# Feed forward inside the attention loop, and numerators with sums of exps in one matmul per head

### Which function is being tuned?

```python
xn = layernorm(x)                              # x: 2 x 8192 x 1024, float32
# attention, 16 heads of 64; keys and values from a strided depthwise convolution (4096 rows)
q  = xn @ q_w.T + q_b
xd = conv1d(xn, conv_w, stride=2, pad=1, groups=C) + conv_b
k, v = xd @ k_w.T + k_b, xd @ v_w.T + v_b
att = softmax(q k^T / 8);  a = (att @ v) @ out_w.T + out_b
# feed forward with ternary weights, hidden size 4096
def ternary_linear(x, w):
    alpha = mean(abs(w)); w_t = sign(w) * (abs(w) > 0.5 * alpha)
    rms = sqrt(sum(x * x, -1)) / sqrt(d)
    return (x / (rms + 1e-8)) @ w_t.T
f = ternary_linear(gelu(ternary_linear(xn, w_up)), w_down)
y = x + a + f
```

### What was edited?

The sums of exps no longer have matmuls of their own. Values are stored with 64 columns of ones between the two heads of a pair (192 columns per 128 keys), so that one 128-column matmul per head gives numerators in one half of the partitions and sums in the other; both banks are copied by VectorE at the end of a block, and the reciprocal runs in two halves. Two steps form a cycle (512 cycles). When a cycle has feed-forward work, TensorE takes the scores of two steps, the values of two steps, and then a number of feed-forward matmuls that a schedule (`lay_out`, computed as the kernel is built) fixes in advance. Absolute sums and ternary tiles move to the front of the attention, up to one tile a cycle. Up groups are copied from PSUM to a stage by VectorE, and ScalarE takes one GELU of 128x2048 for four groups, between exps. What down gives, with x and the bias added, is stored to HBM scratch; after the attention only the output projection and its addition remain.

```diff
+JOB_AT = []
+for _j in range(2 * NTERN):
+    JOB_AT.append(1 + 8 * _j // 5 if _j < NTERN + 8 else JOB_AT[-1] + 1)
+WORK = [("thr", 0, 0, 1), ("thr", 0, 1, 1), ("r1", 0, 0, NB)]
+for _u in range(NOWN):
+    WORK += [("up", _u, fc, G) for fc in range(FG)]
+    WORK += [("dn0", _u, 0, FG - 1), ("ss", _u, 0, QSUB), ("dn", _u, 0, 1)]
+    for _i in range(1, 8):
+        if _i == 4 and _u + 1 < NOWN:
+            WORK.append(("r1", _u + 1, 0, NB))
+        WORK.append(("dn", _u, _i, FG))
+GROUPS = [w[:3] for w in WORK if w[0] != "dn0"]
+GR = {w: r for r, w in enumerate(GROUPS)}
+
+
+def lay_out(rate):
+
+
+    made, end, squares = [0] * NCYC, {}, {}
+    wait_sq, pos, done, credit, burst = [], 0, 0, 0.0, {}
+    for c in range(NCYC):
+        for _ in range(1 if c % CPB < 3 or c < JOB_AT[-1] else 2):
+            if wait_sq and wait_sq[0][0] <= c:
+                squares[wait_sq.pop(0)[1:]] = c
+        credit = min(credit + rate, rate + 1.0)
+        left = burst.get(c, 12 if c % CPB == CPB - 1 else int(credit))
+        while left and pos < len(WORK):
+            kind, u, i, mm = WORK[pos]
+            if kind == "thr":
+                ready = JOB_AT[32 * i + 31] + 1
+            elif kind == "r1":
+                ready = 4
+            elif kind == "up" and u == 0:
+                ready = JOB_AT[NTERN + 8 * (i // 8) + 7] + 1
+            elif kind == "dn0" and u == 0:
+                ready = JOB_AT[-1] + 1
+            elif kind == "ss":
+                last = (u, FG - 1)
+                ready = squares[last] + 1 if last in squares else NCYC
+            else:
+                ready = 0
+            if c < ready:
+                break
+            n = min(left, mm - done)
+            made[c] += n
+            done, left, credit = done + n, left - n, credit - n
+            if done == mm:
+                if kind != "dn0":
+                    end[kind, u, i] = c
+                if kind == "up" and i % BAT == BAT - 1:
+                    burst[c + 2] = 22
+                    wait_sq += [(c + 3, u, f) for f in range(i - BAT + 1, i + 1)]
+                pos, done = pos + 1, 0
+        credit = max(credit, 0.0)
+    return (made, end, squares) if pos == len(WORK) else None
+
+
+MADE, END, SQUARES = next(x for x in (lay_out(2.0 + 0.1 * k) for k in range(100)) if x)
...
+        def exps(n):
             s.wait_ge(p_qk, n + 1)
             if n >= NPT:
+                s.wait_ge(p_av, n - NPT + 1)
             s.activation(PTW[n % NPT][:, :], pW[n % 2][:, :], AF.Exp, bias=0.0, scale=SCALE).then_inc(a_e, 1)
+        def gelus(u, b):
+            k = u * NBAT + b
+            s.wait_ge(v_f, GR["up", u, b * BAT + BAT - 1] + 1)
+            s.activation(hT[:, b * BAT * QTS:(b + 1) * BAT * QTS], stage[k % 2][:, :], AF.Gelu).then_inc(a_g, 1)
...
+        exps(0)
+        exps(1)
+        for c in range(NCYC + 2):
+            for n in (2 * c + 2, 2 * c + 3):
+                if n < NBLK * KVG:
+                    exps(n)
+            for u in range(NOWN):
+                for b in range(NBAT):
+                    if c == END["up", u, b * BAT + BAT - 1] + 1:
+                        gelus(u, b)
...
+        def ternary(j):
+            b, jj = j % 2, j - NTERN
+            wi, it = job_tile(j)
+            if wi == 0:
+                c = (it // 4) * F + (it % 4) * WT
+                dst = wup8[:, c:c + WT]
+            else:
+                dst = wdn8[:, it * WT:(it + 1) * WT]
+            v.wait_ge(d_tl[b], 16 * (j // 2 + 1))
+            if jj == 0:
+                v.wait_ge(v_thr, 2)
+            else:
+                v.wait_ge(v_tern, jj)
+            v.tensor_scalar(tb[:, :], twb[b][:, :], nthr_t[wi][:, 0:1], None, ALU.is_lt).then_inc(v_cmp, 1)
+            v.wait_ge(v_cmp, jj + 1)
+            v.scalar_tensor_tensor(dst, twb[b][:, :], thr_t[wi][:, 0:1], tb[:, :],
+                                   ALU.is_gt, ALU.subtract, saturate=False).then_inc(v_tern, 1)
...
+            v.tensor_copy(denb[0:64, :], pAV[0][64:128, 0:QTS])
+            v.tensor_copy(rawb[0:64, :], pAV[0][0:64, 0:QTS]).then_inc(v_lo, 1)
+            v.tensor_copy(denb[64:128, :], pAV[1][0:64, 0:QTS])
+            v.tensor_copy(rawb[64:128, :], pAV[1][64:128, 0:QTS]).then_inc(v_hi, 1)
+
+        def norm_half(blk, h):
+            v.wait_ge(v_lo, blk + 1)
+            v.wait_ge(v_hi, blk + 1)
+            v.reciprocal(denb[:, h * 256:h * 256 + 256], denb[:, h * 256:h * 256 + 256]).then_inc(v_rcp, 1)
...
+                v.tensor_mul(hsq[:, :], h, h).then_inc(v_sq, 1)
+                v.wait_ge(v_sq, n - u)
+                v.tensor_add(hacc[:, :], hacc[:, :], hsq[:, :]).then_inc(v_acc, 1)
...
+            elif kind == "up":
+                k = u * NBAT + i // BAT
+                if k >= 2:
+                    v.wait_ge(a_g, k - 1)
+                v.tensor_copy(stage[k % 2][:, (i % BAT) * QTS:(i % BAT + 1) * QTS],
+                              bank[:, 0:QTS]).then_inc(v_f, 1)
...
+        for c in range(NCYC):
+            blk = c // CPB - 1
+            if c % CPB < 2 and blk >= 0:
+                norm_half(blk, c % CPB)
+            elif c % CPB == 2 and blk >= 0:
+                norm_out(blk)
+            for j in range(2 * NTERN):
+                if JOB_AT[j] == c:
+                    if j < NTERN:
+                        abs_sum(j)
+                    else:
+                        ternary(j)
+            for u in range(NOWN):
+                if c == (2 if u == 0 else END["dn", u - 1, 2]):
+                    diagonals(u)
+                for h in range(4):
+                    if c == END["r1", u, 0] + 1 + h:
+                        scale_rows(u, (2 * h, 2 * h + 1))
+            for (u, fc), at in SQUARES.items():
+                if at == c:
+                    square(u, fc)
+            if c % CPB == CPB - 1:
+                norm_copies(blk + 1)
+            for kind, u, i in GROUPS:
+                if c == (END["ss", u, 0] + 2 if (kind, i) == ("dn", 0) else END[kind, u, i]):
+                    read_group(kind, u, i)
...
+            c = kc * VW
+            for hd in heads:
+                if kc == 0 and blk >= 1:
+                    t.wait_ge((v_lo, v_hi)[hd], blk)
+                ins = t.matmul(pAV[hd][:, 0:QTS], vg[(blk // NQT) % 2][:, c + hd * 64:c + hd * 64 + 128],
+                               PTW[n % NPT][:, hd * 512:hd * 512 + QTS], start=(kc == 0), stop=(kc == KVG - 1))
+            if hd == 1:
+                ins.then_inc(p_av, 1)
...
+            def bank(kind, u, i):
+                r = GR[kind, u, i]
+                if r >= 2:
+                    t.wait_ge(v_f, r - 1)
+                return pF[r % 2]
...
+                for fc in range(FG):
+                    b = bank("up", u, fc)
+                    if fc == 0:
+                        t.wait_ge(v_xf, G * (u + 1))
+                    if u == 0:
+                        t.wait_ge(v_tern, 8 * (fc // 8 + 1))
+                    for dc in range(G):
+                        ins = t.matmul(b[:, 0:QTS], wup8[:, dc * F + fc * 128:dc * F + fc * 128 + 128],
+                                       xf[:, dc * QTS:(dc + 1) * QTS], start=(dc == 0), stop=(dc == G - 1))
+                        if dc == G - 1:
+                            ins.then_inc(p_f, 1)
+                        yield
...
+        work = feed_forward()
+        for c in range(NCYC):
+            n = 2 * c
+            more = n + 2 < NBLK * KVG
+            if more:
                 scores(n + 2)
-            values(n)
-            if n % 2 == 1:
-                exp_sums(n)
...
+            if MADE[c] or c % CPB == 0:
+                if more:
+                    scores(n + 3)
+                if c % CPB == 0:
+                    for hd in range(2):
+                        values(n, [hd])
+                        values(n + 1, [hd])
+                else:
+                    values(n)
+                    values(n + 1)
             else:
+                values(n)
+                if more:
+                    scores(n + 3)
+                values(n + 1)
+            for _ in range(MADE[c]):
```

More of the change, by code:

```diff
@@ L37 @@
 NBLK = G * NQT
+VW = 192
+KVW = KV + KVG * VW
+NCYC = NBLK * KVG // 2
+CPB = KVG // 2
+BAT = 4
+NBAT = FG // BAT
 def w_tile(w, width, it):
@@ L68 @@
 KUSE = "".join(2 * kn[0] for kn in KST)
+JOB_AT = []
+for _j in range(2 * NTERN):
+    JOB_AT.append(1 + 8 * _j // 5 if _j < NTERN + 8 else JOB_AT[-1] + 1)
+UP_TILE = [(t % 8) * 4 + t // 8 for t in range(32)]
+WORK = [("thr", 0, 0, 1), ("thr", 0, 1, 1), ("r1", 0, 0, NB)]
[6 more added lines that the diff above has]
+        WORK.append(("dn", _u, _i, FG))
@@ L132, in build_nc @@
     kst = [sb(f"kst{i}", [128, 4 * 512], BF16, scope_f) for i in range(3)]
-    vst = [sb(f"vst{i}", [128, 2 * D], BF16, scope_f) for i in range(3)]
+    vst = [sb(f"vst{i}", [128, G * 2 * VW], BF16, scope_f) for i in range(3)]
     cacc = [sb(f"cacc{i}", [128, CKV], F32, scope_f) for i in range(3)]
@@ L154, in build_nc @@
```

(200 more changed lines are left out.)

392 lines of the change are left out of this document (150 added, 242 removed).

### What did one profiled run look like?

How to read it: one execution, slowest core, us unless ns; L and a number is a source line. 1 busy time by engine, 2 the same in 40 slices (tenths; PEclk the granted TensorE clock), 3 DMA queues, 4 the chain that set the end, 5 groups by cost and what they waited for, 6 DMA issues and landing times.

```text
span 1902.4 us, 30816 instructions; the slowest of 8 cores (1883.1 to 1902.4 us)
## 1 busy us (share of the span) xinstructions
PE 1770.5 (93%) x10400; PEld 689.4 (36%) x10400; DVE 871.6 (46%) x1039; ACT 1264.0 (66%) x1500; POOL 102.1 (5%) x105
## 2 busy tenths in 40 slices
PE   3699999998889999999999999999999999999998
PEld 2344444432222322223222222222244444444443
DVE  5675877304235343332534444453565182471641
ACT  2565766468889999999999999999941030120210
POOL 1010112100000000000000000000020010200200
PEclk9888899999999999999999999999999999999999
DMA  9964451343142251422423224222240210201101
GB/s 234 248 227 144 156 189 56 125 153 111 45 117 81 61 158 51 125 67 66 140 72 113 76 68 123 90 65 70 68 89 1 78 34 23 89 1 55 35 1 45
DMA packets 85471, 178.23 MB, mean 94 GB/s; under 512 B 37957, under 2 KB 53317, under 8 KB 82506
## 3 DMA queue, kind: packets, MB, share of 16 engines
q1 hardware_dynamic: 68986, 138.51, 24.4%
q0 software_dynamic: 12112, 33.56, 6.3%
q10 hardware_dynamic: 4224, 4.19, 0.7%
HBM read 151.08 MB, written 33.55 MB: 97 GB/s over the span
## 4 chain that ended last, share of the span: by engine, by line
PE 72%; ACT 13%; issue 6%; DVE 4%; DMA 3%; SPq 1%; ACTq 0%; DVEq 0%; POOLq 0%
PE pw L929 12%; ACT owT_sb L530 12%; PE pw L1047 12%; PE pw L1019 12%; PE pw L940 11%; PE pw L952 6%; PE pw L889 5%; PE pw L875 5%; PE pw L1030 3%; PE pw L863 2%; PE pw L979 2%; DMA twb<-wupT 2%; PE pt L843 2%; DVE stat L569 1%; DMA xbuf<-x_rot 1%
## 5 line engine op out<-in xcount | busy, mean ns | idle before, releaser
L530 ACT ACTIVATE owT_sb<-pw 128x1024 bf16<-128x1024 f32 x1024 | 947.1, 1058 | 37.4 <-PE pw L931 36.0
L929 PE MATMUL pw<-owT_sb,hT 64*128 64x512 bf16 x1024 | 390.0, 381 | 56.1 <-ACT owT_sb L530 8.7
L940 PE MATMUL pw<-owT_sb,hT 128*64 128x512 bf16 x1024 | 413.7, 404 | 0.4 <-ACT owT_sb L530 0.4
L942 PE MATMUL pw<-owT_sb,hT 128*64 128x512 bf16 x1024 | 413.7, 404 | 0.0
L931 PE MATMUL pw<-owT_sb,hT 64*128 64x512 bf16 x1024 | 397.0, 388 | 0.0
L1019 PE MATMUL pw<-xf,wup 128*128 128x512 bf16 x1024 | 221.7, 379 | 0.0
L1047 PE MATMUL pw<-wdn,hT 128*128 128x512 fp8e4 x1024 | 221.7, 379 | 0.0
L952 PE MATMUL pw<-owT_sb,ones_bf 128*32 128x512 bf16 x2048 | 205.0, 390 | 11.9 <-DVE denb L717 11.8
L929 PEld LDWEIGHTS pw<-owT_sb,hT 64*128 64x128 bf16 x1024 | 94.4, 92 | 326.9 <-issue 326.5
L940 PEld LDWEIGHTS pw<-owT_sb,hT 128*64 128x64 bf16 x1024 | 108.7, 106 | 233.4 <-issue 233.4
L536 ACT ACTIVATE hT<-pw 128x512 bf16<-128x512 f32 x128 | 76.1, 598 | 135.3 <-PE pw L1019 135.3
(11 more groups left out here) (98 smaller groups left out, 1550.7 us busy)
## 6 DMA issues: line engine op xcount, KB each, us to landing
twb<-wupT SPq DMA_DIRECT2D x64, 512.0 KB, 4.0
twb<-wdnT SPq DMA_DIRECT2D x64, 512.0 KB, 4.3
xbuf<-x_rot SPq DMA_DIRECT2D x15, 2048.0 KB, 12.5
kt_sc<-kst POOLq DMA_DIRECT2D x16, 512.0 KB, 4.0
vp_sc<-vst POOLq DMA_DIRECT2D x16, 512.0 KB, 3.8
xo<-x_rot SPq DMA_DIRECT2D x16, 512.0 KB, 3.8
y<-xo POOLq DMA_DIRECT2D x16, 512.0 KB, 2.9
hT<-kt_sc SPq DMA_DIRECT2D x7, 1024.0 KB, 5.8
```

The source lines that it names most:

```text
L530: s.activation(PTW[n % NPT][:, :], pW[n % 2][:, :], AF.Exp, bias=0.0, scale=SCALE).then_inc(a_e, 1)
L929: t.matmul(pW[n % 2][:, 0:QTS], k_tile[0:64, kc * 128:(kc + 1) * 128], q_tile[0:64, col:col + QTS], start=True, stop=True)
L940: t.matmul(pNum[blk % 2][0:64, 0:QTS], v_tile[:, kc * 128:kc * 128 + 64], PTW[n % NPT][:, 0:QTS], start=(kc == 0), stop=(kc == KVG - 1))
L942: t.matmul(pNum[blk % 2][64:128, 0:QTS], v_tile[:, kc * 128 + 64:kc * 128 + 128], PTW[n % NPT][:, 512:512 + QTS], start=(kc == 0), stop=(k ...
```

### How long did it take before?

| What | Value |
|---|---|
| Median of 3 runs | 1899.04 us (1896.38 to 1902.08) |
| The profiled execution: its time, the span of its slowest core | 1903.98 us, 1902.4 us |
| TensorE, ScalarE, VectorE busy over the span | 93%, 66%, 46% |
| Window 700 to 1000 us (attention): TensorE, ScalarE, VectorE busy; clock | 282.59, 293.87, 113.66 us; 1.00 |
| Window 1550 to 1900 us (feed forward): the same | 345.77, 53.98, 145.91 us; 1.00 |
| Last exps in the chain of waits end; the first up matmul starts | 1388.23 us; 1391.69 us |
| 64 output projection matmuls of one unit in the chain | 13.81 us |
| GELU of 128x512, x128 | 598 ns |
| VectorE: copy of a 128x512 bank; reciprocal of 128x512, x32 | 690 ns; 3357 ns |
| VectorE: square, add of 128x1024, x60 each | 1348, 1288 ns |
| Load of one weight tile of 512 KB, issue to landing | 4.0 us |

### Faster or slower?

Slower: a run takes 2.4% more time than it did.

The changed kernel is slower: 1968.12 us is the median of its four executions (1943.67 to 2114.52), against 1899.01 before. The ratio to the kernel before is 1.0235 (95% interval 1.0215 to 1.0256), about 45 us.

The account below looks back on a forecast made before the run. ScalarE was to bound the first 103 cycles, VectorE's tiles, block ends and loads to price the next 68, TensorE to bound the last 341; 426 + 198 + 224 + 904 + 60 made 1812 us, expected 1815, range 1745 to 1890.

Parts of the forecast that it names:

- front end: Before the attention: 426 us, counted back from the attention's end at 1389 us with about 960 us for 1024 steps.
- cycles 0 to 102: First 103 attention cycles, without feed forward: 1.92 us of ScalarE each, 198 us.
- The 68 cycles of the ternary tiles: Next attention cycles: 2.04 us of VectorE a tile, with block ends, squares and loads about 3.3 us a cycle, 224 us.
- the last cycles: Last 341 attention cycles, bound by TensorE: 341 x 1.5 us plus about 1,810 matmuls of 0.217 us, 904 us.
- The cost of a cycle without feed forward: TensorE in one attention cycle: 6 x 0.217 + 2 x 0.1 = 1.5 us, against 1.92 of ScalarE.
- The price of a change of shape: On TensorE, switching between narrow and whole matmuls costs about 0.1 us.
- The strongest way to slower: In the attention, late VectorE bank copies stall TensorE, bursts miss GELU batches: 32 x 4.4 = 141 us return, about 1955 us.
- 4.4 us a batch: GELU with two table loads on ScalarE, 2 x 1.28 + 1.85 us, covered by a burst of 22 matmuls (4.8 us).
- The output projection at the end: After the attention: output projection and end take 60 us.

### Why was the prediction wrong?

The forecast was 1815 us and faster; the changed kernel took 1944 us, 45 us more than the kernel before. The table shows it by stretch of the profiled cores, with the terms of the forecast's sum cut at the same blocks. Blocks 0 to 10 are cycles 0 to 175: 198 us for the first 103 cycles, 224 for the next 68, and 13 for five cycles with 27 feed-forward matmuls make 435; the other cycles make 904 - 13 = 891.

| Stretch, us | before | forecast | after | after, without weight preparation |
|---|---|---|---|---|
| front end | 403.7 | 426 | 389.0 | 394.6 |
| blocks 0 to 10 | 349.6 | 435 | 529.4 | 403.2 |
| blocks 11 to 31 | 634.7 | 891 | 960.0 | 958.6 |
| rest | 514.4 | 60 | 64.1 | 62.0 |
| sum | 1902.4 | 1812 | 1942.5 | 1818.4 |

**The main cause of the slower time is the weight preparation, packed into the first 171 of 512 cycles.** With the absolute sums, the ternary tiles and their loads left out, and every matmul, exp and GELU kept, the kernel took 1818.87 us, 4.2% faster than the kernel before: the interleaving without it is 80 us ahead (while that kernel still prepares its weights), and the preparation takes back 125. Before, the same work lay under the whole attention, four tiles to a block, in VectorE's slack: in blocks 11 to 31 of the kernel before VectorE was busy 274 of 635 us, and a block took 634.7 / 21 = 30.2 us. Now it is asked for at up to a tile a cycle, by an engine that works in order and also owes TensorE the bank copies at the end of a block and of every up group. With VectorE late, TensorE stands at those copies and at the last ternary tile (15 us), the scores behind them come late, and ScalarE waits for scores 110 us in blocks 7 to 10 alone.

1. The terms that failed are those of blocks 0 to 10, 94 us together (529 against 435). By the starts of the exps, cycles 0 to 102, priced by ScalarE alone at 1.92 us each (198), took 238 us: the loads that the absolute sums wait for had been put at nothing, and without the loads these cycles took 206. The 68 cycles of the ternary tiles, priced at about 3.3 us each (224), took 261.5 us, 3.8 a cycle (245 without the loads, 189 without the preparation), and the five behind them, where a down matmul stands for the last tile, 30 in place of 13. For the tiles I had named the right engine, but added up average durations of it. The trace shows what the average leaves out: VectorE waits for loads in order with all else, and whatever it is late by at a block's end stops the other two engines (at the end of block 0 the value matmuls stand 20 us for the copies). Without the loads, with all of VectorE's work kept, the kernel took 60 us less; of the 125 us, VectorE's own work then accounts for the other 65. With a third buffer, and the loads asked for earlier, 38 of the 60 came back (1907.17 us). With nothing left out, but the ternary tiles spread over 102 cycles in place of 68, the kernel took 1888.92 us, 0.7% faster than before: the packing counts, not only the amount.

2. That the last cycles are bound by TensorE held in the main: taking the preparation off VectorE, or 67 us of table loads off ScalarE in this stretch, moved it by at most 2.5 us in 960. Its size was 69 us short (891 against 960). The cost of a cycle without feed forward, 1.5 us of TensorE plus 0.217 for each feed-forward matmul, holds only for cycles with four or more of them; a cycle with three takes as long as one with four (2.37 and 2.41 us in the timeline), because its second scores wait for an exp. In blocks with 67 feed-forward matmuls, 16 x 1.5 + 67 x 0.217 = 38.5 us are forecast and 39.9 measured, which over 21 blocks is an estimated 21 x 1.4 = 29 of the 69 us. Most of the rest, about 36 us, lies in seven blocks, most of them around the up groups and one at the very end, each 3 to 7 us above what that steady rate gives; what each of them waits for was not tried.

3. The price of a change of shape between narrow and whole matmuls, about 0.1 us, stood: behind four feed-forward matmuls of 0.217 us the scores start 0.09 us late (0.96 us after the first of them), and the values behind the scores 0.10 us late. The Trainium skill, TensorEngine Tiling (Array Packing), Key Properties, says that changing the tiling mode drains TensorE; the trace agrees, with these 0.1 us a change.

4. The strongest way to slower in the forecast had the right chain (copies on VectorE late, TensorE in order behind them) at the wrong place: it was to lay bare the GELU batches, at 141 us. That its 1955 us comes near the 1944 measured is luck. The 1.85 us for a GELU in its 4.4 us a batch had no row behind it, but was near: a GELU took 1.91 us. With Identity in place of GELU, so that no tables are loaded, the kernel took 1940.31 us, and its interval and that of the changed kernel overlap: where feed-forward matmuls are left to burst, they cover a batch. The copies were late in the preparation instead.

5. The front end was taken as 426 us, from the steps counted back from the end of the attention, with a wrong product: 1024 steps of (947.1 + 37.4) / 1024 us are 984 us and not 960, which gives 404. The first exp of that core stood at 403.7 us, and in the kernel after at 389.0, where other cores of the kernel before stood too (385.0 to 389.8). That error of 37 us was on the other side and hid part of the rest. The output projection at the end (60 forecast, 64 measured) was right.

### What carries over to other kernels?

When two stages are merged so that their big engine is full, look at the work that used to hide under the longer of them: it now has to be done before the merged part can start, and its engine also serves the merged part. Price such a stretch by what an in-order engine owes to others and when, not by its busy time; here VectorE, 76% busy, held up TensorE and ScalarE, 70% and 58% busy. Before removing work, try spreading it: one line that moved the preparation from 68 to 102 cycles was worth 58 us.

### What did the runs show of the hardware that was not expected?

A switch of ScalarE's tables costs its load and little beside it here. Timeline of ScalarE in the kernel after:

```profile
1098.16 1.94 ACT L664 ACTIVATE ptw<-pw 128x1024 bf16<-128x1024 f32 x2 [0.70 <-PE pw L1109]
1100.12 1.28 ACT L669 ACT_TABLE_LOAD   x1
1101.41 1.91 ACT L669 ACTIVATE hT<-stage 128x2048 bf16<-128x2048 f32 x1
```

From the end of the exps at 1100.10 us to the start of the GELU it is 1.31 us. With Identity in place of GELU, and so without a load, the same instruction started 0.12 us before the end of the exps, which makes 1.43 us a switch, 0.15 more than the load. The Trainium skill, ScalarE: Activation LUTs, What ACT_TABLE_LOAD costs, has the same 1283 ns for the load, but about 1380 ns of drain on top, 2.66 us a switch; the trace has no such drain of 1.38 us, and the measurement decides.

A stop of TensorE is paid for twice. Windows of the kernel after: the stop in which a down matmul waits for the last ternary tile, the matmuls right behind it, and a later stretch (PEclk is the third column from the end):

```profile
892.10:907.00 14.90, 0.00 (x0) 0.00 (x0) 9.84 (x10) 0.25 (x1) 0.00 (x0) 0.63 0.42 137
907.00:911.50 4.50, 4.43 (x12) 1.14 (x13) 0.00 (x0) 1.87 (x2) 0.54 (x1) 0.50 0.68 232
920.00:935.00 15.00, 14.65 (x78) 5.94 (x77) 8.45 (x12) 10.44 (x14) 0.56 (x1) 1.00 0.02 9
```

After 15 us without a matmul the granted clock is at 0.50, the lower of its two levels (1.2 of 2.4 GHz), and four down matmuls take 1.86 us (at 907.07 us) where four of them later, at the higher level, take 1.03 (at 992.03 us). Blocks 7 to 10 had a mean clock of 0.84, and 0.98 when the preparation was left out.
